# A new order for steps 0 and 1 of a gated cross-attention kernel: second values, turned probabilities and third queries

### What is the reference?

```python
def xattn(query, key, value, position_ids, src_mask, Wq, Wk, Wv, Wo):   # H, KVH, D = 32, 8, 128
    q = (query @ Wq).reshape(nb, q_len, H, D).transpose(0, 2, 1, 3)
    k = (key @ Wk).reshape(nb, q_len, KVH, D).transpose(0, 2, 1, 3)
    v = (value @ Wv).reshape(nb, q_len, KVH, D).transpose(0, 2, 1, 3)
    q = q * cos + _rotate_half(q) * sin
    k = k * cos + _rotate_half(k) * sin
    k = jnp.repeat(k, GROUPS, axis=1)
    v = jnp.repeat(v, GROUPS, axis=1)
    scores = jnp.einsum('bhqd,bhkd->bhqk', q, k) / jnp.sqrt(jnp.float32(D))
    scores = jnp.where(mask == 0, jnp.float32(-1000000000.0), scores)
    x = jnp.einsum('bhqk,bhkd->bhqd', jax.nn.softmax(scores, axis=-1), v)
    return x.transpose(0, 2, 1, 3).reshape(nb, q_len, H * D) @ Wo
x = x + jnp.tanh(g_xattn[0]) * xattn(_layernorm(x), ctx_4096, ctx_4096, pos, mask, Wq, Wk, Wv, Wo)
x = x + jnp.tanh(g_ffn[0]) * (_layernorm(x) @ w)      # w: int8 kernel, 512x512, as float32
```

### Which lines change?

TensorE projects both second values ahead of turning the probabilities of step 0; unit 5 goes to another bank (`o_b[0]`). The two query projections for step 2 stand one ahead of the attention product of step 0 and one behind the scores of step 1, and in step 1 all four heads of the first output product come ahead of turning the probabilities. The lists of ScalarE, VectorE and GpSimd follow: the high parts of the third queries and of the first output weights come earlier, the low parts of the third keys go into the softmax of step 1, both low halves of the attention result come ahead of masking in step 1, and GpSimd does the output weights ahead of the second keys' sum.

```diff
--- before.py
+++ after.py
@@ -136,7 +136,7 @@
         res_b, q_b, kv_b, st_b, o_b = bank[0:2], bank[2:4], bank[4], bank[5], bank[6:8]
         fold_b = bank[4:6]
 
-        unit_b = {1: o_b[0], 2: o_b[1], 4: o_b[1]}
+        unit_b = {1: o_b[0], 2: o_b[1], 4: o_b[1], 5: o_b[0]}
 
 
         x_in, c_in = ([sem(f"{n}_in{t}") for t in range(TILES)] for n in "xc")
@@ -360,8 +360,8 @@
                 sin_q(1, p)
                 sum_q(1, p)
             sin_k(1)
+            low_results(0)
             sum_k(1)
-            low_results(0)
             for g in range(1, KV - 1):
                 sin_q(g + 1, 0)
                 sum_q(g + 1, 0)
@@ -488,16 +488,16 @@
             act.wait_ge(gates_in, 16)
             nc.scalar.activation(gates[:, 2:4], gates[:, 0:2], ACT.Tanh).then_inc(gate_ok, 1)
             high("Q", 2, 0)
+            high("Q", 2, 1)
             exponentials(0)
             empty_unit(3)
             empty_unit(4)
-            empty_turned(0)
-            high("Q", 2, 1)
             high_keys(2)
             empty_unit(5)
-            high_o(0)
+            empty_turned(0)
             high("O", 0, 0)
             high("O", 0, 1)
+            high_o(0)
             for g in range(1, KV):
                 if g + 2 < KV:
                     high("Q", g + 2, 0)
@@ -693,18 +693,23 @@
 
             pe.wait_ge(v_lo_ok, TILES)
             project_unit(4)
+            project_unit(5)
             turn_probs(0)
-            project_unit(5)
-
-            pe.wait_ge(v_lo_ok, TILES + 1)
+            project_q(2, 0)
+
+            pe.wait_ge(v_lo_ok, 2 * TILES)
             attend(0)
             scores(1)
+            project_q(2, 1)
             for g in range(1, KV - 4):
-                project_q(g + 1, 0)
-                project_q(g + 1, 1)
-                result(g - 1, 0, range(0, 2))
+                ahead = 2 if g > 1 else GROUP
+                if g > 1:
+                    project_q(g + 1, 0)
+                    project_q(g + 1, 1)
+                result(g - 1, 0, range(0, ahead))
                 turn_probs(g)
-                result(g - 1, 0, range(2, GROUP))
+                if ahead < GROUP:
+                    result(g - 1, 0, range(ahead, GROUP))
                 if g in UNIT_OF_STEP:
                     project_unit(UNIT_OF_STEP[g])
                     attend(g)
@@ -952,29 +957,31 @@
             subtract_maxima(0)
             cos_q(1, 1)
             normalise(0)
+            low("Q", 2, 0)
             cos_k(1)
             low_values(1, 0)
+            low_values(1, 1)
             low_probs(0)
-            low("Q", 2, 0)
             low("Q", 2, 1)
-            low_values(1, 1)
             for g in range(1, KV):
-                if 1 < g < KV - 1:
+                if g < KV - 1:
                     low_o(g - 1)
                 mask_scores(g)
                 subtract_maxima(g)
-                if g in (1, KV - 1):
+                if g == KV - 1:
                     low_o(g - 1, range(0, 1))
+                elif g == 1:
+                    low("K", 2, 0)
                 elif g + 2 < KV:
                     low("Q", g + 2, 0)
                 normalise(g)
-                if g in (1, KV - 1):
+                if g == KV - 1:
                     low_o(g - 1, range(1, 2))
+                if g == 1:
+                    low("K", 2, 1)
                 if g + 1 < KV:
                     cos_q(g + 1, 0)
-                if g == 1:
-                    low_keys(2)
-                elif g < KV - 4:
+                if 1 < g < KV - 4:
                     low("Q", g + 2, 1)
                 if g + 1 < KV:
                     cos_q(g + 1, 1)
```

### What did one profiled run look like?

The page is one execution under the profiler, slowest core; times in us unless marked ns, Lnnn a source line. Parts: engine busy times, 40 slices in busy tenths (PEclk is TensorE's granted clock), DMA queues, the critical chain, the costliest instruction groups (busy, mean ns, idle before and its releaser), DMA issues.

```text
span 167.1 us, 2731 instructions; the slowest of 8 cores (165.1 to 167.1 us)
## 1 busy us (share of the span) xinstructions
PE 155.7 (93%) x1041; PEld 138.3 (83%) x1041; DVE 129.8 (78%) x175; ACT 94.4 (57%) x141; POOL 92.3 (55%) x60
## 2 busy tenths in 40 slices
PE   6398999999999799999999999999989999999990
PEld 6288998999689698997998989889869978668870
DVE  1776699979999999998999479649787833975374
ACT  3086797677787639188548374862971546462020
POOL 1700185839949996359109780997599398300000
PEclk9999999999999999999999999999999999999999
DMA  5899914996307029954395707025600000000003
GB/s 130 202 255 398 338 47 153 300 331 216 137 0 251 0 73 377 263 175 118 143 275 224 251 0 251 0 35 220 249 2 4 0 0 2 0 6 0 0 0 126
DMA packets 5293, 23.18 MB, mean 139 GB/s; under 512 B 864, under 2 KB 1376, under 8 KB 3232
## 3 DMA queue, kind: packets, MB, share of 16 engines
q1 hardware_dynamic: 5040, 22.74, 41.6%
q0 software_dynamic: 96, 0.26, 0.5%
q10 hardware_dynamic: 144, 0.00, 0.0%
HBM read 22.48 MB, written 0.52 MB: 138 GB/s over the span
## 4 chain that ended last, share of the span: by engine, by line
PE 68%; DVE 16%; ACT 4%; issue 4%; POOL 4%; DMA 2%; DVEq 0%; SPq 0%; POOLq 0%; ACTq 0%
PE bank L545 18%; PE bank L547 17%; PE bank L546 17%; PE bank L622 8%; DVE probs L888 4%; PE bank L650 3%; DMA x_sb<-in_x 2%; PE bank L551 2%; POOL q_rot L341 2%; ACT q_swap L381 2%; PE bank L632 2%; DVE probs L880 2%; DVE soft L886 2%; POOL q_swap L329 2%; DVE probs L896 1%
## 5 line engine op out<-in xcount | busy, mean ns | idle before, releaser
L545 PE MATMUL bank<-xt_hi,wq_lo 128*128 128x256 f32 x128 | 36.7, 287 | 0.0
L329 POOL TENSOR_TENSOR q_swap<-q_swap,sin_q_t 128x512 f32<-128x512 f32 x16 | 24.0, 1502 | 22.8 <-ACT q_swap L381 22.8
L546 PE MATMUL bank<-xt_lo,wq_hi 128*128 128x256 f32 x128 | 36.0, 281 | 0.0
L547 PE MATMUL bank<-xt_hi,wq_hi 128*128 128x256 f32 x128 | 36.0, 281 | 0.0
L341 POOL TENSOR_TENSOR q_rot<-q_cos,q_swap 128x512 f32<-128x512 f32 x16 | 28.9, 1808 | 3.1 <-DVE q_cos L872 1.8
L545 PE MATMUL bank<-wo_hi,o_lo 128*128 128x512 f32 x64 | 26.5, 413 | 0.9 <-DVE o_lo L901 0.9
L839 DVE TENSOR_TENSOR wq_lo<-stage,wq_hi 128x1024 fp32r<-128x1024 f32 x16 | 25.0, 1570 | 1.5 <-ACT wq_hi L381 1.5
L547 PE MATMUL bank<-wo_hi,o_hi 128*128 128x512 f32 x64 | 25.3, 396 | 0.0
L546 PE MATMUL bank<-wo_lo,o_hi 128*128 128x512 f32 x64 | 25.3, 395 | 0.0
L545 PEld LDWEIGHTS bank<-xt_hi,wq_lo 128*128 128x128 f32 x128 | 24.1, 188 | 0.0
L546 PEld LDWEIGHTS bank<-xt_lo,wq_hi 128*128 128x128 f32 x128 | 24.1, 188 | 0.0
(11 more groups left out here) (126 smaller groups left out, 313.9 us busy)
## 6 DMA issues: line engine op xcount, KB each, us to landing
stage<-in_wo SPq DMA_DIRECT2D x8, 1024.0 KB, 5.9
stage<-in_wq SPq DMA_DIRECT2D x7, 1024.0 KB, 7.2
stage<-in_wk SPq DMA_DIRECT2D x3, 512.0 KB, 7.3
stage<-in_wq SPq DMA_DIRECT2D x2, 512.0 KB, 10.6
stage<-in_wv SPq DMA_DIRECT2D x2, 512.0 KB, 11.9
stage<-in_wv SPq DMA_DIRECT2D x1, 1024.0 KB, 6.4
x_sb<-in_x SPq DMA_DIRECT2D x2, 256.0 KB, 3.5
ctx_sb<-in_ctx SPq DMA_DIRECT2D x2, 256.0 KB, 5.8
```

The costliest lines, as they stand in the source:

```text
L329: nc.gpsimd.tensor_tensor(sw, sw, across(sin_q_t, 2), ALU.mult).then_inc(q_sin_ok, 1)
L545: nc.tensor.matmul(to, a_lo, b_hi, start=start, stop=False)
L546: nc.tensor.matmul(to, a_hi, b_lo, start=False, stop=False)
L547: return nc.tensor.matmul(to, a_hi, b_hi, start=False, stop=stop)
```

### How long did it take before?

| | us |
|---|---|
| time, median of 3 runs | 168.23 (168.11 to 168.32) |
| profiled execution: time | 168.87 |
| its span, slowest core (all cores) | 167.1 (165.1 to 167.1) |
| TensorE matmuls busy | 155.7 (93%) |
| VectorE busy | 129.8 (78%) |
| ScalarE busy | 94.4 (57%) |
| GpSimd busy | 92.3 (55%) |
| TensorE's clock granted, mean of the slowest core | 0.999 |

### Faster or slower?

The edit cost 2.0% of the run time.

The kernel got slower, by about 2%: 171.75 us median of 6 runs (170.65 and up) against 168.18 of before, ratio 1.0197 with a 95% interval of 1.0168 to 1.0226. The prediction was 167.5 us, between 166.6 and 168.7. Some executions are left out of the ratios here, since the clock of a whole die was low in them.

A forecast was written before the change was run, and what follows sets the result against it. TensorE, busy almost without a break from 37 to 117 us, was taken as the bound. Two more heads (1.4 us) done by the turn, less 0.6 returned at GpSimd, left about 0.7 us gain: 167.5 us, between 166.6 and 168.7.

The forecast's parts named there:

- All three gaps, 1.42 us, should close.: TensorE's idle before step 0's turned probabilities (0.18 us), the attention product (0.36) and the first output product (0.88) would vanish.
- Turned probabilities of step 1 as late as before with two more heads done: On TensorE in step 1, the turn would still start at 57.9 us, with two more heads (1.4 us) behind it.
- GpSimd giving back 0.6 of the 1.4 us at the scores of step 2: Rotated queries for step 2 would be ready about 65.7 us but needed at 65.1, returning 0.6 of the 1.4 us.
- VectorE runs about 1 us late into step 2, which has room for it: On VectorE entering step 2, a lateness of about 1 us would be absorbed.
- nothing later undoes the gain: After step 2, the remaining gain of about 0.7 us, 0.4%, would last.
- the 2.2 forecast: The softmax of step 1, masking to normalised, would end at 57.9 us instead of 55.73.
- The way to the other side that was named: VectorE, full from 58.6 to 68.4 us, pushes step 1's softmax another 1.5 us: 168.9 us; slower overall 0.22.

### Why was the prediction wrong?

The main cause of the slowdown: the new order makes VectorE start masking the scores of step 2 1.7 us later (34.7 and not 33.0 us behind the first scores), the rotated queries of step 3, which need all that VectorE and GpSimd do behind that masking, come 2.2 us later, and TensorE waits 1.43 us for them on every core, where it had not waited. Behind this wait the granted clock fell to 1.2 GHz on four of eight cores, at 3.1 us for the worst. With VectorE spared one low part of the query weights, all but 8 of its 1024 columns, the wait and the fallen clocks went and the kernel took 167.74 us, ratio to before 0.9979 (0.9944 to 1.0014), against 171.75 us. The profile splits the loss into 1.3 us of order and up to 3.1 us of clock; the slowest core's span grew by less, 2.8 us, as that core of before had begun its scores 2.0 us later.

Two things make VectorE late, and each is enough to keep the wait. With the moved query projection put back behind the scores of step 1 the wait stayed at 1.4 us where the clock had held till there (172.22 us); with half of GpSimd's low parts of the first output weights left out it stayed too (170.26 and 171.13 us); with both it was gone, and masking of step 2 came at 33.0 us as before the change. That last kernel was no faster, 171.3 us and more, as another wait, 1.7 us ahead of the attention product, let the clock fall on three cores.

Point by point:

- "All three gaps, 1.42 us, should close." Two closed, 0.18 and 0.88 us. The third, 0.36 us ahead of the attention product, was misread: it was idle time of the weight loads, while the matmul in front ran to 46.92 us and the attention product began at 46.85. So there was 1.06 us to win, and the scores of step 1 came 2.5 us later, not 2.2. One core, 3, had a new wait of 0.67 us ahead of the moved query projection, for the low part of its weights.
- Turned probabilities of step 1 as late as before with two more heads done, and GpSimd giving back 0.6 of the 1.4 us at the scores of step 2, a net 0.8 us. Near: the turn came 0.4 us later, all waits of TensorE up to the scores of step 2 came to 0.5 to 1.0 us a core, and it was 0.6 us ahead at the scores of step 2. (By the prediction's own terms TensorE arrives at the turn at 57.5 us and not at 57.3, as two products of 2.8 us follow 51.9; the turn waits either way.)
- "VectorE runs about 1 us late into step 2, which has room for it", and nothing later undoes the gain. This step failed. VectorE was 1.7 us late at the masking of step 2, and I had not counted the room. It can be read in the trace of before: the last rotation for step 3 ran from 77.93 us for 2.15, so was ready at 80.1, and the scores of step 3 began at 81.1. The room was 1.0 us. Counted from the first scores, the queries were ready at 44.7 us before and 46.9 after, 2.2 us later, and TensorE could take them at 45.7 and 45.5: 1.0 us of room became 1.4 us of wait.
- Why VectorE was later than forecast: the softmax of step 1 ended 2.4 us late, near the 2.2 forecast, but VectorE made good only 0.7 us of it by the masking of step 2. Durations of the old order did not hold in the new one, since VectorE and GpSimd hold each other up: the first low part of the output weights behind that softmax took 2.3 us on every core (1.2 before), as GpSimd now has no gap beside it (1.4 us on core 0 before). In the same way one low part of query weights took 3.42 us where it began 0.04 us behind GpSimd's output weights (core 7) and 1.21 where it began 0.27 us ahead of them (core 1). With the projection put back the subtraction of the maxima took 1.90 us beside GpSimd's full output weights, and 0.69 with half of them left out. On the cores where VectorE was not so held it idled instead, 1.8 us on core 1, for the attention result that now comes later. The Trainium skill, page "SBUF — State Buffer", section "Who interferes with whom", states that a VectorE instruction with two SBUF inputs contends with a GpSimd instruction that reads SBUF, that the pair of ports they share is locked by one of them, and that the order of issue decides who blocks. This case's traces agree: which of the two came first made the 3.42 or the 1.21 us, the reduction of one input kept its 0.69 us beside the same GpSimd work, and the held subtraction ended 0.55 us after GpSimd's did.
- The way to the other side that was named (VectorE pushing the softmax of step 1 by another 1.5 us, 168.9 us) named the right engine, but not the place: the softmax of step 1 came only 0.2 us later than forecast, and the loss arose two steps on, at the scores of step 3.
- The clock was in no term of the sum. It turned 1.3 us of lost order into 3.6 us of time. With the wait filled with products of no use no core's clock fell, and TensorE's last end, behind the first scores, came at 130.4 instead of 132.7 us, although the filler itself delayed the scores of step 3 by 0.8 us; the time of the runs was 170.78 us. The Trainium skill, page "TensorE: Matmul & The Clock Gate", section "What's actually happening", says that the clock has these two levels and that activity releases the throttle; the granted 0.50 and 1.00 in this trace agree.

What stays open: why equal waits of 1.43 us let the clock fall on some cores and not on others. And VectorE's new list, GpSimd's swap of the weights with the keys' sum and the four heads ahead of the turn were none of them undone by itself.

### What carries over to other kernels?

When work moves ahead of an engine's wait, follow each engine that is full to the next hand-over and count the room there in microseconds before calling it enough; here it was 1.0 us, and the queries came 2.2 us later. Where two engines share ports, durations belong to the order they were measured in: put the two timelines side by side and look for instructions of one that end just behind those of the other. And on eight cores price a new TensorE wait at more than its length, since the time is that of the core whose clock fell.

### What did the runs show of the hardware that was not expected?

- In this stage, from one profile of each kernel: where TensorE's longest wait was 1.05 us or less (before the change, with less work for VectorE, with the wait filled), no clock of eight fell. Behind the waits of 1.4 us it fell on four of eight cores, and on five of eight with half of GpSimd's weights left out; behind 1.66 to 1.96 us, with the pair put back as well, on three of eight; behind 3.7 us, with the pair alone moved, on all eight. With only the pair put back it fell behind 1.66 to 1.94 us on two of seven cores, on the eighth behind 3.06 us, and on two of the five that came to a further wait of 1.4 us with their clock still high. In the kernel after, a fall cost 3.1 us on three cores, twice the wait ahead of it, and 1.5 us on one.
- One more hold-up did not add to another: moving the query pair back made the scores of step 1 1.1 us earlier and the masking of step 2 no earlier: in both kernels the subtraction of the maxima of step 1 ended 18.8 us behind the first scores (core 1 with the pair ahead, core 6 with it put back), 0.55 us after GpSimd let go of the output weights.
- An f32 identity product of 128 columns took 0.22 us each (2.45 us for eleven), and one of a split product with 256 columns 0.12 us from start to start.
